# Summing the states of a selective scan: VectorE joins two states and adds the skip term, TensorE sums the rest

## The chip, the cores and the metric

The kernel runs on one core of a Trainium2 chip. The metric is the device time of one execution in microseconds; lower is better. The engines of the core run side by side, each through its own queue, and meet at semaphores: TensorE (PE, with its weight loads as PEld), VectorE (DVE), ScalarE (ACT), GpSimd (POOL) and SyncE (SP), which issues most of the DMAs.

## The reference

A block of three layers over x of 16 x 64 tokens, 512 wide, all in float32. Each adds to x.

```python
x = x + xattn(layernorm(x), ctx, ctx)          # 16 heads of 64, two tokens to a row; 512 context rows a batch
x = x + selective_scan_layer(layernorm(x))
x = x + moe(layernorm(x))                      # 16 experts, top 4, routing by groups

# the middle layer (D_INNER = 1024, 16 states)
x_inner = x @ x_proj_w.T
xc = silu(causal_conv4(x_inner) + conv_b)
B = x @ B_proj_w.T
C = x @ C_proj_w.T
delta = softplus(x @ dt_proj_w.T + dt_proj_b)
A = -exp(A_log)
def step(h, inp):
    x_t, dt, B_t, C_t = inp
    A_disc = exp(dt[:, :, None] * A[None])
    h = A_disc * h + dt[:, :, None] * B_t[:, None, :] * x_t[:, :, None]
    y_t = einsum('bds,bs->bd', h, C_t) + D[None, :] * x_t
    return h, y_t
y = scan(step) over the 64 tokens
return y @ out_proj_w.T
```

The change concerns `y_t`: the sum over the 16 states of state times C, plus the skip term D * x_t.

## The kernel before

The 16 batches are cut into four groups of 4 batches (256 tokens, two tiles of 128). The work of the groups is pipelined by hand: while group g+1 goes through cross attention on TensorE and ScalarE, VectorE runs the scan of group g. The order on every engine is the order in which the code is written; each engine waits on semaphores only.

The scan of a group has 16 states. For each state j VectorE does three passes over 128 x 2048 values: u times B (`L1360`), the scan itself (`L1363`), and state times C (`L1367`). ScalarE supplies the decay exp(delta*A) of each state (`scan_decay`, `L1111`) in one of three buffers `dA`, and state times C is written back over the decay. For groups 0 to 2 (`SUMMED`) TensorE then adds the 16 results in PSUM: `sum_state` multiplies each by the identity and accumulates in four banks (`y_bank`, `L684`), four 128x128x512 matmuls for a state, which the profile counts as eight instructions. The skip term D*x, kept in `th_tmp` (a part of the buffer `queries_ctx`), is the first of these accumulations (`start_sum`, `L678`), and ScalarE computes it (`y_start`, `L1080`). Group 3 adds its states on VectorE (`L1370`, `L1374`), beside the first wave of experts; the change leaves it as it is.

Places that the prediction speaks of, in the order of one turn from group g to g+1:

- At the end of attention of group g+1 come its projections (`L777`); VectorE does the convolution (`conv`, `L1323`) interleaved with the last state of group g, then `scan_inputs` (`L1331` waits for ScalarE's tanh, `L1337` for its softplus logarithm `L1067`).
- TensorE sums the last two states after its projections, transposes a normed tile (`L581`), and waits for `copy_sum`: ScalarE copies the four sums from PSUM (`L1088`), for groups 0 and 1 behind the softplus logarithm, for group 2 ahead of it. Then comes the output projection (`out_proj`, `L795`), whose result VectorE adds to x (`add_tiles`, `L1305`).
- VectorE goes on with the states 0 and 1 of the next group. TensorE does the query projection (`L633`), the key bias (`L639`), the skip pass (`L678`), for groups 0 and 1 the transposes and router logits of the expert layer (`L581`, `L601`), and the context queries (`L663`), which ScalarE copies over `queries_ctx` (`L964`) in turn with the decays of states 2 to 5. VectorE routes (`route`, from `L1404`, which waits for the logits' exponential on ScalarE, `L923`) and goes on with state 2.
- The scores follow (`L696`, `L705`, `L717`), with one state summed in each of the eight attention units.

A decay buffer is free for state n+3 when TensorE has summed state n:

```python
elif j < NS - 1:
    act.wait_ge(state_summed, n - NDEC + 1)
```

## Time and profile before

| what | value |
|---|---|
| median of 3 runs | 1291.8 us (1289.04 to 1298.3) |
| the profiled execution | 1291.31 us, span 1289.4 us, mean granted clock of TensorE 0.946 |
| TensorE busy | 1128.8 us (88%) |
| VectorE busy | 882.7 us (68%) |
| ScalarE busy | 623.6 us (48%) |
| sums on TensorE, `L684` | 384 instructions, 172.6 us |

The span is the time from the first to the last instruction of the profiled execution; 1.9 us lie around it. Busy shares are averages over stages that have different limits, so the timeline of each stage says more. A granted clock of 1.00 is 2.4 GHz, 0.50 is 1.2 GHz.

### The profile page before, as it was taken

How to read it: one execution, taken by the hardware profiler on the slowest of the kernel's cores; microseconds unless marked ns; L12 is line 12 of the kernel's file. 1: busy time of each engine (PE TensorE's matmuls, PEld its weight loads, DVE VectorE, ACT ScalarE, POOL GpSimd, SP SyncE). 2: the span in 40 equal slices, each digit the busy share in tenths (PEclk: the TensorE clock that was granted, in tenths of full speed). 3: DMA queues.
4: the chain of work that ended last, by engine and by line, in shares of the span. 5: the costliest groups of instructions: out<-in, count | busy, mean ns of one | idle time of the engine just before them, and what ended most of it. 6: DMA issues, size and time to landing. Idle time of an engine off the chain costs nothing.

```text
span 1289.4 us, 13313 instructions
## 1 busy us (share of the span) xinstructions
PE 1128.8 (88%) x4276; PEld 720.5 (56%) x4276; DVE 882.7 (68%) x954; ACT 623.6 (48%) x1378; POOL 134.2 (10%) x113
## 2 busy tenths in 40 slices
PE   5997879998999899999899998338999999999992
PEld 4885645764755676665477664314554445454451
DVE  1312579999678899977999995569999966133312
ACT  4542665673577466475756546224555422322220
POOL 0000111000000070000043000040000001133002
PEclk9997889999999899999999999569999999999997
DMA  8367567777500354500144140069999976999994
GB/s 290 115 212 297 209 213 236 245 247 258 190 8 18 95 179 126 157 9 17 50 129 148 44 149 6 9 241 321 377 378 365 366 276 214 379 379 407 411 362 130
DMA packets 115188, 266.27 MB, mean 207 GB/s; under 512 B 11280, under 2 KB 44208, under 8 KB 115120
## 3 DMA queue, kind: packets, MB, share of 16 engines
q1 hardware_dynamic: 99248, 207.22, 46.4%
q0 software_dynamic: 15872, 58.20, 11.8%
q8 instruction: 35, 0.57, 0.2%
q14 instruction: 33, 0.27, 0.1%
HBM read 197.07 MB, written 68.32 MB: 206 GB/s over the span
## 4 chain that ended last, share of the span: by engine, by line
PE 51%; DVE 32%; ACT 7%; DMA 5%; issue 3%; POOL 1%; SPq 1%; POOLq 0%; ACTq 0%; DVEq 0%
DVE state L1363 12%; PE bank L816 9%; PE bank L684 6%; PE bank L777 6%; PE bank L717 6%; DVE state L1360 6%; PE bank L696 5%; PE bank L837 4%; PE bank L795 3%; DMA queries_ctx<-in_xp_t 3%; PE bank L748 3%; DVE decay L1367 2%; DVE state L1370 2%; DVE y_acc L1374 2%; PE bank L633 2%
## 5 line engine op out<-in xcount | busy, mean ns | idle before, releaser
L1363 DVE TENSOR_TENSOR_SCAN state<-decay,state 128x2048 f32<-128x2048 f32 x64 | 283.0, 4422 | 18.1 <-ACT decay L1111 17.2
L816 PE MATMUL bank<-expert_w,block_x_t 128*128 128x512 f32 x496 | 225.8, 598 | 3.6 <-ACT block_x_t L1165 3.6
L684 PE MATMUL bank<-decay,params 128*128 128x512 f32 x384 | 172.6, 595 | 2.7 <-DVE decay L1367 2.7
L1652 POOL DMA_INDIRECT dispatched<-ffn_x,slot x32 | 74.1, 2316 | 684.2 <-DVE slot L1456 675.6
L816 PEld LDWEIGHTS bank<-expert_w,block_x_t 128*128 128x128 f32 x496 | 91.1, 194 | 94.7 <-issue 90.4
L1111 ACT ACTIVATE decay<-delta_even,params 128x256 f32<-128x256 f32 x256 | 107.2, 498 | 55.1 <-PE bank L684 52.9
L777 PE MATMUL bank<-normed_t,queries_ctx 128*128 128x256 f32 x512 | 117.1, 390 | 8.9 <-DMA queries_ctx<-in_xp_t 6.0
L717 PE MATMUL bank<-probs,ctx 128*128 128x256 f32 x512 | 117.9, 384 | 7.7 <-ACT probs L1010 7.7
L696 PE MATMUL bank<-ctx,queries_ctx 128*128 128x256 f32 x512 | 121.0, 393 | 1.2 <-issue 1.2
L1511 DVE SCALAR_TENSOR_TENSOR hidden<-hidden,bank 128x256 f32<-128x256 f32 x62 | 26.1, 421 | 137.8 <-ACT hidden L1169 123.0
L1111 ACT ACTIVATE decay<-delta_odd,params 128x256 f32<-128x256 f32 x256 | 106.2, 498 | 28.5 <-PE bank L684 25.1
L837 PE MATMUL bank<-expert_w,hidden_t 128*128 128x512 f32 x248 | 117.0, 594 | 2.9 <-ACT hidden_t L1179 2.9
L684 PEld LDWEIGHTS bank<-decay,params 128*128 128x128 f32 x384 | 71.7, 190 | 79.0 <-issue 74.1
L717 PEld LDWEIGHTS bank<-probs,ctx 128*128 128x128 f32 x512 | 98.0, 192 | 31.3 <-issue 10.0
L777 PEld LDWEIGHTS bank<-normed_t,queries_ctx 128*128 128x128 f32 x512 | 99.3, 196 | 27.3 <-DMA queries_ctx<-in_xp_t 7.8
L1367 DVE TENSOR_TENSOR decay<-state,bc_bcast 128x2048 f32<-128x2048 f32 x48 | 109.5, 2281 | 0.7
L696 PEld LDWEIGHTS bank<-ctx,queries_ctx 128*128 128x128 f32 x512 | 99.3, 198 | 16.6 <-issue 3.1
L1169 ACT ACTIVATE hidden<-bank 128x256 f32<-128x256 f32 x62 | 23.6, 381 | 146.8 <-PE bank L816 142.6
L837 PEld LDWEIGHTS bank<-expert_w,hidden_t 128*128 128x128 f32 x248 | 46.8, 190 | 61.1 <-issue 57.4
L1175 ACT ACTIVATE block_y<-bank 128x512 f32<-128x512 f32 x62 | 37.0, 597 | 81.8 <-PE bank L837 79.1
L1360 DVE TENSOR_TENSOR state<-u_even,bc_bcast 128x2048 f32<-128x2048 f32 x32 | 73.4, 2292 | 3.7 <-DMA bc_bcast<-bc_scratch 2.7
L1360 DVE TENSOR_TENSOR state<-u_odd,bc_bcast 128x2048 f32<-128x2048 f32 x32 | 73.3, 2290 | 0.8
(192 smaller groups left out, 1326.1 us busy)
## 6 DMA issues: line engine op xcount, KB each, us to landing
dispatched<-ffn_x POOLq DMA_DIRECT2D x38, 1024.0 KB, 5.6
expert_w<-in_eg_t SPq DMA_DIRECT2D x62, 512.0 KB
expert_w<-in_eu_t SPq DMA_DIRECT2D x62, 512.0 KB
expert_w<-in_ed_t SPq DMA_DIRECT2D x62, 512.0 KB
ctx<-in_ctx_t SPq DMA_DIRECT2D x32, 512.0 KB, 7.3
ctx<-in_ctx_n SPq DMA_DIRECT2D x32, 512.0 KB, 3.9
bc_bcast<-bc_scratch SPq DMA_DIRECT2D x64, 256.0 KB, 6.2
block_x<-dispatched SPq DMA_DIRECT2D x62, 256.0 KB
```

The lines of the kernel that those rows point to most:

```text
L684: mm = pe.matmul(y_bank[c][:, :], ident, dA[(g * NS + j) % NDEC][:, c * 512:(c + 1) * 512], start=False, stop=(j == NS - 1))
L696: mm = pe.matmul(o, QT[g][:, k, c, qb * P:(qb + 1) * P], ctxT[n % 2][:, c, :], start=(c == 0), stop=(c == DC - 1))
L717: mm = pe.matmul(b[:, cc * Q:(cc + 1) * Q], ctxN[n % 2][:, j, c * P:(c + 1) * P], probT[n % 2][:, j, :], start=(j == 0), stop=(j == KC - 1))
L748: mm = pe.matmul(b[hh * DH:(hh + 1) * DH, 0:GTS[g]], wv[:, c, h * DH:(h + 1) * DH], QT[g][:, :, c, h * TI:(h + 1) * TI], start=(c == 0), s ...
L777: mm = pe.matmul(b[:, kk * gt:(kk + 1) * gt], w[:, c, (k + kk) * P:(k + kk + 1) * P], xT[g][:, c, :], start=(c == 0), stop=(c == DC - 1))
L816: mm = pe.matmul(o, xbT[q % 2][:, c, :], w_gu[q % NW][:, :, c, :], start=(c == 0), stop=(c == DC - 1))
L837: mm = pe.matmul(bank[4 + q % 2][:, :], hidT[q % 2][:, c, :], w_dn[q % NW][:, c, :], start=(c == 0), stop=(c == IC - 1))
L1111: ins = act.activation(dA[n % NDEC][:, k * gt:(k + 1) * gt], dlt[g][:, k, :], ACT.Exp, scale=par[:, c:c + 1])
L1360: step(dve.tensor_tensor(h3, u[g], bs, ALU.mult))
L1363: dve.tensor_tensor_scan(h, dA[n % NDEC][:, 0:sw], h, 0.0, ALU.mult, ALU.add).then_inc(scan_rd, 1)
L1367: dve.tensor_tensor(hc, h3, cs, ALU.mult).then_inc(step_done, 1)
L1652: pool.indirect_dma_start(xd[WAVE_OF[c]], bass.IndirectOffsetOnAxis(slot[:, i:i + 1].bitcast(U32), 0), fx[:, t, :], None).then_inc(dispatc ...
```

## The change

VectorE gets two additions of 128 x 2048 values in each of the groups 0 to 2. `add_skip` adds the skip term into state 0's result, right behind the third pass of state 1; `join_states` adds the result of state 14 into that of state 15, behind the last convolution and ahead of `scan_inputs`. TensorE has no `start_sum`, and sums 15 states: state 0 (when the skip term is in it, with `start=True`), 1 to 13, and 15 (when joined). ScalarE's first copy over `queries_ctx` waits until the skip term has been read, and the decay buffer of state 14 is free when joined.

```diff
--- before.py
+++ after.py
@@ -102,6 +102,8 @@
 LEAD, TAIL, PRE = 4, 2, 2
 SCAN_PARTS = 4
 SUMMED = range(NGR - 1)
+JOINED = NS - 2
+PE_SUMS = [j for j in range(NS) if j != JOINED]
 NDEC = 3
 STATS_UNIT = 3
 
@@ -337,6 +339,8 @@
         scan_rd = sem("decay_read")
         step_done = sem("scan_step_done")
         state_summed = sem("state_summed")
+        skip_added = sem("skip_term_added")
+        joined = sem("state_joined")
         acc_rdy = sem("y_acc_copied")
         zero_rdy = sem("zero_rows_ready")
         cleared = sem("dispatch_rows_cleared")
@@ -639,8 +643,6 @@
                     mm = pe.matmul(b[0:H, 0:GTS[g]], par[:, C_BK + m * H:C_BK + (m + 1) * H], qT[g][:, m, :],
                                    start=(m == 0), stop=(m == DC - 1))
                 mm.then_inc(a_full, 1)
-                if g > 0:
-                    start_sum(g - 1)
                 if g >= 2:
                     ffn_logits(g - 2)
                 if g == 0:
@@ -671,18 +673,19 @@
                 pe.wait_ge(q_free, (g + 1) * QPAIRS)
                 pe.wait_ge(a_free, ja.n)
 
-            def start_sum(g):
-
-                pe.wait_ge(ys_rdy, g + 1)
-                for c in range(NBK * GTS[g] // 512):
-                    pe.matmul(y_bank[c][:, :], ident, th_tmp[g][:, c * 512:(c + 1) * 512], start=True, stop=False)
-
             def sum_state(g, j):
 
-                pe.wait_ge(step_done, g * NS + j + 1)
+                if j == JOINED:
+                    return
+                if j == 0:
+                    pe.wait_ge(skip_added, g + 1)
+                elif j == JOINED + 1:
+                    pe.wait_ge(joined, g + 1)
+                else:
+                    pe.wait_ge(step_done, g * NS + j + 1)
                 for c in range(NBK * GTS[g] // 512):
                     mm = pe.matmul(y_bank[c][:, :], ident, dA[(g * NS + j) % NDEC][:, c * 512:(c + 1) * 512],
-                                   start=False, stop=(j == NS - 1))
+                                   start=(j == 0), stop=(j == NS - 1))
                 mm.then_inc(state_summed, 1)
 
             def scores(g, k):
@@ -951,6 +954,8 @@
                 if g >= 2:
                     ffn_copy(g - 2)
                     ffn_logits(g - 2)
+                if g > 0:
+                    act.wait_ge(skip_added, g)
                 lead = list(range(2, LEAD + 2)) if g > 0 else []
                 if len(lead) > DC:
                     scan_decay(g - 1, lead.pop(0))
@@ -1083,7 +1088,7 @@
 
             def copy_sum(g):
 
-                act.wait_ge(state_summed, NS * (g + 1))
+                act.wait_ge(state_summed, len(PE_SUMS) * (g + 1))
                 for c in range(NBK * GTS[g] // 512):
                     ins = act.activation(acc_s[g][:, c * 512:(c + 1) * 512], y_bank[c][:, :], ACT.Copy)
                 ins.then_inc(acc_rdy, 1)
@@ -1093,8 +1098,10 @@
                 last, j = divmod(n - NDEC, NS)
                 if last not in SUMMED:
                     act.wait_ge(scan_rd, n - NDEC + 1)
+                elif j == JOINED:
+                    act.wait_ge(joined, last + 1)
                 elif j < NS - 1:
-                    act.wait_ge(state_summed, n - NDEC + 1)
+                    act.wait_ge(state_summed, len(PE_SUMS) * last + PE_SUMS.index(j) + 1)
                 else:
                     act.wait_ge(d_full, D_OUT[last])
 
@@ -1373,6 +1380,17 @@
                         dve.wait_ge(ys_rdy, g + 1)
                     dve.tensor_tensor(acc_s[g], acc_s[g], h, ALU.add).then_inc(step_done, 1)
                     dve.wait_ge(step_done, n + 1)
+
+            def add_skip(g):
+
+                h = dA[g * NS % NDEC][:, 0:NBK * GTS[g]]
+                dve.wait_ge(ys_rdy, g + 1)
+                dve.tensor_tensor(h, h, th_tmp[g], ALU.add).then_inc(skip_added, 1)
+
+            def join_states(g):
+
+                a, b = (dA[(g * NS + j) % NDEC][:, 0:NBK * GTS[g]] for j in (JOINED, JOINED + 1))
+                dve.tensor_tensor(b, b, a, ALU.add).then_inc(joined, 1)
 
             def rank(out, v, n, tie, c):
 
@@ -1557,6 +1575,8 @@
                 for s in range(LEAD):
                     if s > 0:
                         scan_step(g, s)
+                    if s == 1:
+                        add_skip(g)
                     if s == 1 and g >= 1:
                         route(g - 1)
                 for k in range(NUS[g + 1]):
@@ -1592,6 +1612,7 @@
                     if k // 2 in range(SCAN_PARTS - 1):
                         scan_step(g, late[0], parts=(k // 2,))
                     conv(g + 1, k)
+                join_states(g)
                 scan_inputs(g + 1)
                 scan_step(g + 1, 0)
                 add_tiles(g)
```

Two places show how the rows stand. The line numbers of the changed kernel are a few higher. TensorE at the start of attention of group 1, before:

```order
L639 MATMUL bank<-q_t,params 8x256 [waits bankA_free]
L639 MATMUL bank<-q_t,params 8x256 x3
L678 MATMUL bank<-queries_ctx,params 128x512 [waits y_started]
L678 MATMUL bank<-queries_ctx,params 128x512 x3
L663 MATMUL bank<-q_t,attn_weights 128x256 [waits ctx_queries_copied,bankD_free]
L663 MATMUL bank<-q_t,attn_weights 128x256 x3
```

and with the change:

```order
L643 MATMUL bank<-q_t,params 8x256 [waits bankA_free]
L643 MATMUL bank<-q_t,params 8x256 x3
L665 MATMUL bank<-q_t,attn_weights 128x256 [waits ctx_queries_copied,bankD_free]
L665 MATMUL bank<-q_t,attn_weights 128x256 x3
L665 MATMUL bank<-q_t,attn_weights 128x256 [waits bankA_free]
```

The two rows of the skip pass (four matmuls) are gone from between the key bias and the context queries.

TensorE at the end of the projections of group 1, before:

```order
L777 MATMUL bank<-normed_t,queries_ctx 128x256 [waits bankA_free]
L777 MATMUL bank<-normed_t,queries_ctx 128x256 x7
L684 MATMUL bank<-decay,params 128x512 [waits scan_step_done]
L684 MATMUL bank<-decay,params 128x512 x3
L684 MATMUL bank<-decay,params 128x512 [waits scan_step_done]
L684 MATMUL bank<-decay,params 128x512 x3
L581 MATMUL bank<-params,normed 128x128 [waits bankA_free,norm_ready]
```

and with the change:

```order
L780 MATMUL bank<-normed_t,queries_ctx 128x256 [waits bankA_free]
L780 MATMUL bank<-normed_t,queries_ctx 128x256 x7
L687 MATMUL bank<-decay,params 128x512 [waits state_joined]
L687 MATMUL bank<-decay,params 128x512 x3
L585 MATMUL bank<-params,normed 128x128 [waits bankA_free,norm_ready]
```

One of the two sums is gone, and the other waits for the joined state.

VectorE at the same end of group 0 and at the start of the next group, with the change; the last convolution steps (`u_odd<-probs`), the join and `scan_inputs`:

```order
L1330 SCALAR_TENSOR_TENSOR u_odd<-probs,params,u_odd 128x256 [waits dve_step]
L1330 SCALAR_TENSOR_TENSOR u_odd<-probs,params,u_odd 128x256
L1393 TENSOR_TENSOR decay<-decay 128x2048
L1338 SCALAR_TENSOR_TENSOR queries_ctx<-queries_ctx,u_odd 128x2048 [waits tanh_ready]
L1344 SCALAR_TENSOR_TENSOR delta_odd<-delta_odd,queries_ctx 128x1024 [waits softplus_ready,dve_step]
```

and, further on, state 1 of group 1, the skip addition and the first instruction of routing:

```order
L1367 TENSOR_TENSOR state<-u_odd,bc_bcast 128x2048 [waits bc_in1,ffn_x_ready]
L1370 SCALAR_TENSOR_TENSOR state<-decay,state 128x2048 [waits decay_ready,dve_step]
L1374 TENSOR_TENSOR decay<-state,bc_bcast 128x2048 [waits decay_read]
L1388 TENSOR_TENSOR decay<-decay,queries_ctx 128x2048 [waits y_started,scan_step_done]
L1422 TENSOR_SCALAR route_score<-route_logits 128x32 [waits logits_ready]
```

Before, these places had no addition: `L1331` followed the convolution, and `L1404` (route_score) followed state times C directly.

## Rows read from the trace of the kernel before

**Rows 1.** The page: busy us, share, instructions; the chain by engine.

```profile
PE 1128.8 (88%) x4276; PEld 720.5 (56%) x4276; DVE 882.7 (68%) x954; ACT 623.6 (48%) x1378; POOL 134.2 (10%) x113
PE 51%; DVE 32%; ACT 7%; DMA 5%; issue 3%; POOL 1%; SPq 1%; POOLq 0%; ACTq 0%; DVEq 0%
```

**Rows 2.** Groups by line: busy us, mean ns, idle before and releaser.

```profile
L1367 DVE TENSOR_TENSOR decay<-state,bc_bcast 128x2048 f32<-128x2048 f32 x48 | 109.5, 2281 | 0.7
```

**Rows 3.** Timeline 178 to 189 us: start, duration, engine, instruction, idle before.

```profile
178.58 3.70 PE L678 MATMUL bank<-queries_ctx,params 128*128 128x512 f32 x8
...
179.02 2.29 DVE L1360 TENSOR_TENSOR state<-u_even,bc_bcast 128x2048 f32<-128x2048 f32 x1
188.71 4.42 DVE L1363 TENSOR_TENSOR_SCAN state<-decay,state 128x2048 f32<-128x2048 f32 x1 [7.40 <-ACT decay L1111]
...
183.39 2.06 ACT L964 ACTIVATE queries_ctx<-bank 128x512 f32<-128x512 f32 x4 [4.07 <-PE bank L663]
```

**Rows 4.** Timeline 354 to 365 us: TensorE, VectorE, ScalarE, end of group 0.

```profile
355.03 7.03 PE L684 MATMUL bank<-decay,params 128*128 128x512 f32 x16
361.90 1.04 PE L581 MATMUL bank<-params,normed 128*128 128x128 f32 x8
364.26 13.97 PE L795 MATMUL bank<-out_w,decay 128*128 128x512 f32 x32 [1.33 <-issue]
...
354.44 2.29 DVE L1331 SCALAR_TENSOR_TENSOR queries_ctx<-queries_ctx,u_odd 128x2048 f32<-128x2048 f32 x1 [3.98 <-ACT queries_ctx L1072]
...
359.56 2.00 ACT L1067 ACTIVATE queries_ctx<-queries_ctx 128x1024 f32<-128x1024 f32 x2
362.10 2.06 ACT L1088 ACTIVATE decay<-bank 128x512 f32<-128x512 f32 x4 [0.54 <-PE bank L684]
```

**Rows 5.** Timeline 378 to 396 us: VectorE, TensorE; one row of 819 us.

```profile
378.27 0.69 DVE L1305 TENSOR_TENSOR x_tokens<-x_tokens,bank 128x512 f32<-128x512 f32 x1 [0.94 <-PE bank L795]
389.09 2.29 DVE L1367 TENSOR_TENSOR decay<-state,bc_bcast 128x2048 f32<-128x2048 f32 x1
395.79 0.18 DVE L1404 TENSOR_SCALAR route_score<-route_logits 128x32 f32<-128x32 f32 x1 [4.41 <-ACTq L925]
...
393.47 1.93 PE L601 MATMUL bank<-gate_weights,probs 128*128 128x16 f32 x16 [0.88 <-ACTq L915]
...
819.53 3.56 PE L601 MATMUL bank<-gate_weights,route_scratch 128*128 128x16 f32 x16 [0.82 <-ACTq L915]
```

**Rows 6.** Timeline 780 to 794 us: TensorE, VectorE, ScalarE, last summed group.

```profile
781.53 7.03 PE L684 MATMUL bank<-decay,params 128*128 128x512 f32 x16
...
780.95 2.29 DVE L1331 SCALAR_TENSOR_TENSOR queries_ctx<-queries_ctx,u_odd 128x2048 f32<-128x2048 f32 x1 [3.98 <-ACT queries_ctx L1072]
793.14 1.23 DVE L1337 SCALAR_TENSOR_TENSOR delta_odd<-delta_odd,queries_ctx 128x1024 f32<-128x1024 f32 x1 [9.90 <-ACT queries_ctx L1067]
...
788.60 2.06 ACT L1088 ACTIVATE decay<-bank 128x512 f32<-128x512 f32 x4 [3.85 <-PE bank L684]
```

**Rows 7.** TensorE after waits, and a stretch (busy, granted clock, DMA).

```profile
291.12 3.72 PE L717 MATMUL bank<-probs,ctx 128*128 128x256 f32 x16 [2.32 <-ACT probs L1010]
...
431.54 1.12 PE L705 MATMUL bank<-params,probs 128*128 128x128 f32 x4 [3.99 <-ACT probs L996]
432.45 5.97 PE L696 MATMUL bank<-ctx,queries_ctx 128*128 128x256 f32 x16
446.55 3.62 PE L696 MATMUL bank<-ctx,queries_ctx 128*128 128x256 f32 x16
...
644.18 0.66 PE L705 MATMUL bank<-params,probs 128*128 128x128 f32 x4 [3.99 <-ACT probs L996]
644.67 5.31 PE L696 MATMUL bank<-ctx,queries_ctx 128*128 128x256 f32 x16
...
723.03 5.41 PE L717 MATMUL bank<-probs,ctx 128*128 128x256 f32 x16 [1.92 <-ACT probs L1010]
...
431.00:437.00 6.00, 5.46 (x15) 4.57 (x16) 5.86 (x6) 3.35 (x10) 0.00 (x0) 0.50 0.25 62
```

## The prediction

> **What bounds the kernel now.** I read the page first. TensorE is busy 88% of the span and VectorE 68%, but the chain that ended last gives TensorE 51% and VectorE 32% [rows 1]: the two take turns. The engine from which work is taken and the one to which it is given both stand on the chain, so busy time cannot decide. I therefore went through the timeline turn by turn, and looked at which wait ends last at each place that the change touches. There are three turns (end of group g, start of attention of the next), for g = 0, 1, 2, and one more start, of the first attention that has sums beside it (176 to 190 us). In the middle of an attention stage nothing is changed: one state goes through each unit as before, so what a stage gains or loses is fixed at its ends. The first such stage follows TensorE's chain, the second and third VectorE's.
>
> **What is taken away and added.** A pass over one state is eight instructions. Sixteen of them take 7.03 us and eight 3.70 [rows 3, 4], so their pitch is about 0.429 us and a pass costs TensorE 3.43 us. Two passes in each of three groups are 6 x 3.43 = 20.6 us of TensorE. An addition on VectorE has the shape of state times C, 2281 ns [rows 2], and with its issue takes 2.33 us; six make 14.0 us. Neither sum is the answer. Five places follow.
>
> **1. Start of the first summed attention: 2.0 us gained.** The skip pass stands on the chain: it starts at 178.58, and ScalarE's copies begin at 183.39 after 4.07 us of waiting [rows 3]. Without the pass they could begin at 183.39 - 3.63 = 179.76. But they now wait for the skip addition. VectorE starts it where today state 2's first pass starts, 179.02 [rows 3], and ends it at 181.35. So the copies start 183.39 - 181.35 = 2.04 us earlier. State 2 on VectorE moves back by 2.33 us, which costs nothing, as its scan waits 7.40 us for the decay that ScalarE makes behind those copies [rows 3]; that decay moves forward with them. Everything queued behind the waiting copy on ScalarE (decays 2 to 5) moves the same way. Bounds: 0.2 us gained if TensorE's new wait here, about 1.9 us between its first context queries and the copied ones, costs a spell at the low clock (below); 3.6 us if the wait were free.
>
> **2. The join: nothing on VectorE.** VectorE waits 3.98 us for ScalarE's tanh before `L1331` at 354.44, and the same in the last turn at 780.95 [rows 4, 6]. The join needs 2.33 of these 3.98 us. It ends 1.65 us before the tanh, that is about 352.8, and TensorE comes to the sum at 355.03 [rows 4]; so nobody waits for it. Without that cover it would cost 2.33 us a turn.
>
> **3. One sum less at the end of groups 0 and 1: 0.5 us each.** Today the two sums run to about 362.06, and ScalarE's copies of the sum start at 362.10 after a wait of 0.54 [rows 4]. ScalarE's logarithm ends at 361.56, so with TensorE ready 3.43 us earlier ScalarE is late next, and the output projection starts 0.54 us earlier, at 363.72. The other 2.9 us turn into a longer wait of TensorE: the transposes end at 361.90 + 1.04 - 3.43 = 359.51, and the wait before `L795` grows from 1.33 [rows 4] to 4.2 us.
>
> **What that wait does to the clock.** In this trace a TensorE wait of 3.99 us is followed by a granted clock of 0.50, that is 1.2 GHz, at 431 to 437 us. The sixteen instructions behind it take 5.97 us, where they take 3.62 at 2.4 GHz; those behind an equal wait, from 644.67, take 5.31, and those behind one of 1.92 us, at 723.03, take 5.41. A wait of 2.32 us before 291.12 is followed by 3.72 for sixteen, no loss [rows 7]. So short waits sometimes lower the clock, and the longest of about 4 us did. I charge the new wait with L = 1.9 us, between 1.7 and 2.4 from these rows and nearer the smaller ones; bounds 0 and 2.8 (2.35 plus the slow transposes ahead, 1.12 us for four instructions [rows 7]).
>
> The Trainium skill, page "TensorE: Matmul & The Clock Gate", section "Loop structure matters more than you think", speaks against this change: a long wait between bursts of matmuls sends the array to its low clock, and the next burst runs slow. The 3.99 us row agrees and the 2.32 us row shows a wait that was free. Taken strictly, for every wait, the rule would charge place 1 as well and the total gain would be 4.4 us; without it 10.7.
>
> **4. No skip pass in the turns to groups 1 and 2: 0.4 us each, place 3 included.** Here the router logits come behind the skip pass. VectorE ends state 1 at 389.09 + 2.29 = 391.38 and waits 4.41 us for them, until 395.79 [rows 5]. Two things decide the new start of routing. VectorE: its work before hangs on the output projection (the second tile is added at 378.27 after a wait for TensorE [rows 5]), so it ends at 391.38 - 0.54 + 1.9 = 392.74, and with the skip addition at 395.07. The logits: 395.79 - 0.54 + 1.9 - 3.43 = 393.72, if their sixteen instructions take 1.93 us; at the low clock, as at 819 us, they take 3.56 [rows 5], and it is 395.35. Without the dense pass ahead of them I expect the latter. The later of the two is 395.35: 0.44 us gained. From there VectorE's chain carries it through the stage. Bounds: with no loss of clock VectorE decides, 391.38 - 0.54 + 2.33 = 393.17, 2.6 us gained; with L = 2.8 the logits decide, 0.5 us lost. ScalarE's copies wait for the skip addition at these two places too, but behind them VectorE routes for 8 us before it needs the next decay, so that is covered.
>
> **5. The last turn: 3.4 us gained.** For group 2 the copies of the sum come ahead of the logarithm. ScalarE waits 3.85 us for them until 788.60, and VectorE then until 793.14 for the logarithm, 9.90 us [rows 6]. The sums start at 781.53; with one pass less the copies start 3.43 us earlier, and 0.42 us of ScalarE's wait is left, so the whole of it counts. The join, behind `conv` and ahead of 780.95, is done in time. What follows (group 3's state 0, routing, dispatch, experts) is one chain of waits and moves as a whole. Bounds: 3.4 and 0, if the beginning of the expert phase were held by something that doesn't move; I found no such row.
>
> **Sum.** 2.0 + 2 x 0.4 + 3.4 = 6.3 us. From 1291.31 us this gives 1285.0. The median of the runs, 1291.8, is 0.5 us above the profiled execution, within their spread of 9 us, so I leave it at **1285 us**.
>
> **Rivals.**
> - *The clock holds in the new waits.* For it: 2.32 us without a loss [rows 7]. Against: the two new waits are 4.2 us, and both rows of 3.99 lost. Then 2.04 + 2 x 2.62 + 3.43 = 10.7 us, 1280.6. If besides one of the low spells of today (1.7 to 2.4 us each, before 432, 645 and 723 us [rows 7]) falls away because the work has moved, some 13 us, 1278.5.
> - *The gains stop at the ends of the stages.* The first start loses its 2.0 us to a low spell and the two turns come out at zero or slightly below, at L = 2.8. Then 0.2 - 1.0 + 3.4 = 2.6 us: 1288.7.
> - *Slower: more low spells.* The place is TensorE's short waits in and around attention: 2.32 us at 291, the new 1.9 at the first start, and the like at the end of the second stage, which are free today. With all the gains of 10.7 us, three further spells of 2.4 and three of 2.8 (the two new waits, the first start) cost 15.6, and the kernel ends 5 us slower, 1296. It decides once the losses together pass 10.7 us. Against it: the dense sums that stand between the scores are all kept.
> - *The change doesn't do what it says.* The order of instructions shows it does; it can't come out at no change for that reason. VectorE as the new bound everywhere would need the six additions, 14.0 us, in the open; the waits of 3.98 and 4.41 us [rows 4, 5] stand at five of the six.
>
> **Chances.** Forecast, 1283 to 1287.5: 0.50. Clock holds, 1279 to 1283: 0.22; with a spell less besides, below 1279: 0.09. Gains stop at the ends, 1287.5 to 1291.5: 0.13. Slower than before: 0.06. A range of 1279 to 1291 leaves out the outer two, and some of the fourth for the spread of the runs. A measurement of this kernel tells about 1% from no change: below 1278.9 is faster, 0.10; above 1304.7 slower, 0.02; between them 0.88.
>
> **What would show it.** In the new profile: VectorE's wait before `L1331`'s counterpart about 1.6 us in place of 3.98, in all three turns; a TensorE wait of about 4.2 us before the output projections of groups 0 and 1, with a granted clock of 0.50 behind it; ScalarE's wait for the last sums 0.4 in place of 3.85; the wait of 4.41 before routing below 0.5 behind the skip addition. Wrong would be: a full clock behind the 4.2 us (then nearer 1281), VectorE waiting for the skip term of ScalarE, or a last turn whose 3.4 us don't arrive at the end of the experts.

## The result and the profile after

The kernel with the change takes 1285.35 us (median of 20 runs, 1277.22 to 1290.05) against 1291.07 us (20 runs, 1286.46 to 1298.3) before: a ratio of 0.995, 95% interval 0.9934 to 0.9966, that is 6.5 us less, with 4.4 to 8.5 us as its interval. That is under the 1% that a measurement of this kernel is taken to tell from no change, but the interval excludes zero. The forecast was 1285.

The profiled execution of the change took 1277.22 us (span 1275.3, granted clock 0.943). It is the fastest of the 20, 8 us below their median, so its distance of 14.1 us to the profiled execution of before is not what the change is worth. I compare distances between two marks of one trace, and come back to the rest at the end of this section.

The page of the change, busy us and instructions by engine, and the chain by engine:

```profile
PE 1112.0 (87%) x4228; PEld 710.1 (56%) x4228; DVE 895.9 (70%) x960; ACT 623.4 (49%) x1378; POOL 134.1 (11%) x113
PE 55%; DVE 28%; ACT 7%; DMA 5%; issue 3%; POOL 1%; SPq 1%; POOLq 0%; ACTq 0%; DVEq 0%
```

48 instructions are gone from TensorE and 6 are new on VectorE; TensorE is busy 16.8 us less and VectorE 13.2 us more than in [rows 1]. Neither figure resembles the 6.5 us.

**First start (place 1).** The timeline of the change, 177 to 190 us, in place of [rows 3]:

```profile
177.82 2.01 PE L665 MATMUL bank<-q_t,attn_weights 64*128 64x256 f32 x16
178.29 2.29 DVE L1388 TENSOR_TENSOR decay<-decay,queries_ctx 128x2048 f32<-128x2048 f32 x1
180.62 2.06 ACT L969 ACTIVATE queries_ctx<-bank 128x512 f32<-128x512 f32 x4 [2.07 <-DVE decay L1388]
181.75 2.21 PE L665 MATMUL bank<-q_t,attn_weights 64*128 64x256 f32 x16 [1.93 <-ACT queries_ctx L969]
185.94 4.42 DVE L1370 TENSOR_TENSOR_SCAN state<-decay,state 128x2048 f32<-128x2048 f32 x1 [3.15 <-ACT decay L1118]
```

ScalarE's copies now wait for VectorE's skip addition (`L1388`) and no longer for TensorE. They start at 180.62, 2.77 us earlier than in [rows 3]. TensorE's key bias ahead of them starts at 175.99 in place of 176.76, so 0.77 of that was there already: 2.00 us are gained. The scan of state 2 still waits 3.15 us, so the addition ahead of it cost VectorE nothing. TensorE waits 1.93 us and loses no clock behind it (2.21 us, as before). In three of the experiments below the same place gained nothing; the last section has the rows.

**End of group 0 (places 2 and 3).** The timeline, 343 to 373 us, in place of [rows 4] and the first of [rows 5], TensorE, then VectorE, then ScalarE:

```profile
347.82 3.60 PE L687 MATMUL bank<-decay,params 128*128 128x512 f32 x8
351.25 1.04 PE L585 MATMUL bank<-params,normed 128*128 128x128 f32 x8
356.40 16.40 PE L798 MATMUL bank<-out_w,decay 128*128 128x512 f32 x32 [4.11 <-issue]
...
343.18 2.28 DVE L1393 TENSOR_TENSOR decay<-decay 128x2048 f32<-128x2048 f32 x1
347.24 2.29 DVE L1338 SCALAR_TENSOR_TENSOR queries_ctx<-queries_ctx,u_odd 128x2048 f32<-128x2048 f32 x1 [1.78 <-ACT queries_ctx L1077]
353.52 1.23 DVE L1344 SCALAR_TENSOR_TENSOR delta_odd<-delta_odd,queries_ctx 128x1024 f32<-128x1024 f32 x1 [3.99 <-ACT queries_ctx L1072]
372.84 0.69 DVE L1312 TENSOR_TENSOR x_tokens<-x_tokens,bank 128x512 f32<-128x512 f32 x1 [3.35 <-PE bank L798]
...
354.26 2.04 ACT L1093 ACTIVATE decay<-bank 128x512 f32<-128x512 f32 x4
```

The join (`L1393`) lies in the wait for tanh: 1.78 us are left of 3.98, and 1.78 and 1.77 in the other two turns. The sum starts at 347.82 and waits for nobody. ScalarE's copies of the sum (`L1093`) follow the logarithm without a wait; the time that TensorE saves has become its own wait of 4.11 us before the output projection. Measured from the tanh mark (`L1331` before, `L1338` now), that projection starts at +9.16 us in place of +9.82, but takes 16.40 us in place of 13.97. In the second turn it is the same:

```profile
567.41 16.72 PE L798 MATMUL bank<-out_w,decay 128*128 128x512 f32 x32 [4.06 <-ACT decay L1093]
```

Stretches of the change (length, then busy time of PE, PEld, DVE, ACT, POOL, granted clock, DMA share, GB/s) show why:

```profile
355.00:356.40 1.40, 0.00 (x1) 0.03 (x1) 1.40 (x2) 1.40 (x4) 0.00 (x0) 0.50 0.00 0
351.00:357.00 6.00, 1.89 (x10) 1.30 (x9) 3.45 (x3) 5.97 (x10) 0.00 (x0) 0.79 0.00 0
357.00:361.00 4.00, 4.00 (x6) 1.53 (x5) 3.74 (x4) 3.94 (x8) 0.00 (x0) 0.50 0.00 0
361.00:365.00 4.00, 4.00 (x10) 1.74 (x10) 2.99 (x1) 4.00 (x11) 0.00 (x0) 0.96 0.00 0
365.00:370.00 5.00, 5.00 (x13) 2.19 (x12) 4.41 (x3) 4.69 (x10) 0.00 (x0) 1.00 0.01 4
```

The granted clock is 0.50, 1.2 GHz, already in the last 1.4 us of the wait and stays there until shortly after 361 us, nearly 5 us into the projection; from 365 us on it is 1.00, 2.4 GHz. The reader sees it in the counts too: 6 instructions in the 4 us from 357, then 13 in the 5 us from 365. Nearly 5 us at half the clock lose about half of that. The loss is 16.40 - 13.97 = 2.43 us here and 16.72 - 14.00 = 2.72 in the second turn.

**Turn to group 1 (place 4).** 384 to 391 us, in place of the rest of [rows 5]:

```profile
385.97 2.29 DVE L1388 TENSOR_TENSOR decay<-decay,queries_ctx 128x2048 f32<-128x2048 f32 x1
388.18 0.17 DVE L1422 TENSOR_SCALAR route_score<-route_logits 128x32 f32<-128x32 f32 x1
...
384.86 1.93 PE L605 MATMUL bank<-gate_weights,probs 128*128 128x16 f32 x16 [0.82 <-ACTq L918]
...
388.30 2.06 ACT L969 ACTIVATE queries_ctx<-bank 128x512 f32<-128x512 f32 x4 [1.28 <-DVE decay L1388]
```

Routing follows the skip addition at once; its wait of 4.41 us is gone. The logits' sixteen instructions take 1.93 us, full clock, and ScalarE's exponential of them is done 1.2 us before VectorE asks for it. ScalarE's copies wait 1.28 us for the skip addition, and VectorE's next scan, at 399.09, still waits for no decay, as forecast. From the tanh mark to routing it is 388.18 - 347.24 = 40.94 us in place of 395.79 - 354.44 = 41.35, and 41.23 in place of 41.34 in the second turn: 0.41 and 0.11 us gained.

**Last turn (place 5).** 770 to 782 us, in place of [rows 6]:

```profile
771.22 3.60 PE L687 MATMUL bank<-decay,params 128*128 128x512 f32 x8
...
770.64 2.29 DVE L1338 SCALAR_TENSOR_TENSOR queries_ctx<-queries_ctx,u_odd 128x2048 f32<-128x2048 f32 x1 [1.77 <-ACT queries_ctx L1077]
779.40 1.23 DVE L1344 SCALAR_TENSOR_TENSOR delta_odd<-delta_odd,queries_ctx 128x1024 f32<-128x1024 f32 x1 [6.47 <-ACT queries_ctx L1072]
...
774.86 2.06 ACT L1093 ACTIVATE decay<-bank 128x512 f32<-128x512 f32 x4 [0.42 <-PE bank L687]
```

From the tanh mark to `L1344` it is 8.76 us in place of 12.19: 3.43 us gained. It arrives at the next mark, the start of routing in this last turn: 39.09 us from tanh in place of 42.53.

**The sum.** 2.00 + 0.41 + 0.11 + 3.43 = 5.95 us at the places of the change, each read in one profile, against 6.5 (4.4 to 8.5) by the ratio and 5.7 by the medians. The other 8 us between the two profiled executions are not at these places. The largest part is the projection weights of group 0, which arrive by DMA when they arrive; before, then with the change (timeline of TensorE):

```profile
323.73 12.70 PE L777 MATMUL bank<-normed_t,queries_ctx 128*128 128x256 f32 x48 [4.95 <-DMA queries_ctx<-in_xp_t]
```

```profile
318.60 10.63 PE L780 MATMUL bank<-normed_t,queries_ctx 128*128 128x256 f32 x48 [1.04 <-DMA queries_ctx<-in_xp_t]
```

That is 3.91 us of waiting, and the 48 instructions behind it take 2.07 us less. In the profiles of the eight experiments below the same wait is 5.27, 5.83, 1.93, 6.20, 4.96, 2.70, 5.43 and 2.81 us, in no relation to their edits; a comparison of two profiled totals would have credited it to the change. This wait lies behind place 1, so these profiles don't show that all of the 2.00 us of place 1 gets past it. What is left besides lies in the middle of the stages (from routing to the next tanh mark 1.18 and 1.41 us less in the second and third, 1.7 us more in the first for a low spell at 288 us) and in the ends of the program; the last section comes back to it.

### The profile page after: what moved, and what is told of

The parts are those of the page before. It is cut to its first block, busy times and chain, and to the rows that moved or that the text cites. A ratio compares the mean times of both kernels' runs of the same rounds, so it can differ in the third digit from the quotient of the medians.

```text
span 1275.3 us, 13226 instructions
## 1 busy us (share of the span) xinstructions
PE 1112.0 (87%) x4228; PEld 710.1 (56%) x4228; DVE 895.9 (70%) x960; ACT 623.4 (49%) x1378; POOL 134.1 (11%) x113
## 4 chain that ended last, share of the span: by engine, by line
PE 55%; DVE 28%; ACT 7%; DMA 5%; issue 3%; POOL 1%; SPq 1%; POOLq 0%; ACTq 0%; DVEq 0%
PE bank L819 11%; DVE state L1370 10%; PE bank L687 7%; PE bank L699 6%; PE bank L720 6%; PE bank L840 6%; PE bank L780 6%; DVE state L1367 5%; PE bank L798 4%; DVE decay L1374 3%; PE bank L751 3%; ACT decay L1118 2%; DMA bc_bcast<-bc_scratch 2%; DMA queries_ctx<-in_xp_t 2%; PE bank L809 2%
## 5 line engine op out<-in xcount | busy, mean ns | idle before, releaser
L1370 DVE TENSOR_TENSOR_SCAN state<-decay,state 128x2048 f32<-128x2048 f32 x64 | 283.0, 4421 | 12.1 <-ACT decay L1118 11.2
L687 PE MATMUL bank<-decay,params 128*128 128x512 f32 x360 | 165.6, 605 | 6.3 <-DVE decay L1374 6.3
L720 PE MATMUL bank<-probs,ctx 128*128 128x256 f32 x512 | 121.3, 392 | 7.5 <-ACT probs L1015 7.5
L699 PE MATMUL bank<-ctx,queries_ctx 128*128 128x256 f32 x512 | 116.4, 382 | 1.2 <-issue 1.2
L687 PEld LDWEIGHTS bank<-decay,params 128*128 128x128 f32 x360 | 68.5, 194 | 78.8 <-issue 70.3
L699 PEld LDWEIGHTS bank<-ctx,queries_ctx 128*128 128x128 f32 x512 | 96.0, 192 | 15.4 <-issue 3.1
```

The source lines that it names most:

```text
L687: mm = pe.matmul(y_bank[c][:, :], ident, dA[(g * NS + j) % NDEC][:, c * 512:(c + 1) * 512], start=(j == 0), stop=(j == NS - 1))
L699: mm = pe.matmul(o, QT[g][:, k, c, qb * P:(qb + 1) * P], ctxT[n % 2][:, c, :], start=(c == 0), stop=(c == DC - 1))
L720: mm = pe.matmul(b[:, cc * Q:(cc + 1) * Q], ctxN[n % 2][:, j, c * P:(c + 1) * P], probT[n % 2][:, j, :], start=(j == 0), stop=(j == KC - 1))
L1370: dve.tensor_tensor_scan(h, dA[n % NDEC][:, 0:sw], h, 0.0, ALU.mult, ALU.add).then_inc(scan_rd, 1)
```

## The experiments

Theory A is the one of the prediction: the gain is made at five places; at the ends of groups 0 and 1 the join only lengthens a TensorE wait, and the low clock behind that wait eats what the dropped skip pass gives. Theory B: the clock behind those waits doesn't matter (it would be low anyway, or VectorE decides), and the small gain comes from the additions on VectorE being partly in the open. Each experiment was timed beside the kernel before (1289.38 us beside the first four experiments, 1289.25 beside the others, 26 runs each); its ratio is to that kernel. The change itself was not timed again beside them, so it is compared through the two ratios. Diffs are against the kernel with the change. "Turn" is the distance from the tanh mark to the start of routing, in one profile of each kernel: 41.35, 41.34 and 42.53 us before, 40.94, 41.23 and 39.09 with the change.

### Skip addition without the join

```diff
-PE_SUMS = [j for j in range(NS) if j != JOINED]
+JOINED_GROUPS = ()
+PE_SUMS = [[j for j in range(NS) if j != JOINED or g not in JOINED_GROUPS] for g in range(NGR)]
...
-                join_states(g)
+                if g in JOINED_GROUPS:
+                    join_states(g)
```

> Only the skip addition is moved to VectorE; all 16 states are summed on TensorE. Theory by places (each edit is worth what the wait that ends last gives back): 2.0 us at the first start and about 2.1 in each of the two turns, since both sums fill TensorE's time before the output projection and its wait stays at 1.3 us with a full clock; 6.2 us in all, about as much as the whole change, 1285. From ScalarE's tanh (VectorE's scan inputs) to the start of routing 39.3 us instead of 41.35 before and 40.9 with the whole change. Rival (TensorE's removed passes count alike, 5.7 us for six): half the gain, 1288, and the same distance as with the whole change.

1283.25 us (10 runs), ratio 0.9966 (0.9945 to 0.9988). Turns 39.17, 39.16, 42.53. TensorE, end of group 0:

```profile
363.49 13.97 PE L799 MATMUL bank<-out_w,decay 128*128 128x512 f32 x32 [1.33 <-issue]
```

The wait and the length of before return, and the turns to groups 1 and 2 gain 2.18 us each in place of 0.41 and 0.11. So the skip addition alone is worth 2.2 us in each of these turns. The last turn gains nothing: its 3.43 us belong to the join alone. The first start, forecast at 2.0 us, gained nothing in this profile; 2 x 2.18 us are the ratio's 4.4 us (1.5 to 7.1), while the medians give 6.1, near the expected 6.2.

### Join without the skip addition

```diff
+                if g > 0:
+                    start_sum(g - 1)
...
-                if j == 0:
-                    pe.wait_ge(skip_added, g + 1)
-                elif j == JOINED + 1:
+                if j == JOINED + 1:
                     pe.wait_ge(joined, g + 1)
...
-                    if s == 1:
-                        add_skip(g)
```

> Only states 14 and 15 are joined on VectorE; the skip term is a pass of TensorE again. Theory by places: in the turns to groups 1 and 2 the output projection starts 0.5 us earlier but runs 2.4 us longer behind a wait of 4.1 us, so routing starts 1.9 us later in each; the last turn gains 3.4. Together 0.4 us lost, 1291.5, no difference from the kernel before; the output projection takes 16.4 us in both turns instead of 13.97. Rival (passes count alike): 1288.

1291.7 us (12 runs), ratio 1.0011 (0.999 to 1.0031). Turns 43.15, 43.19, 39.09. TensorE at the end of group 0 and before routing of the next, and VectorE's wait there:

```profile
362.26 16.43 PE L804 MATMUL bank<-out_w,decay 128*128 128x512 f32 x32 [4.10 <-issue]
393.93 1.93 PE L605 MATMUL bank<-gate_weights,probs 128*128 128x16 f32 x16 [0.88 <-ACTq L924]
...
396.25 0.18 DVE L1426 TENSOR_SCALAR route_score<-route_logits 128x32 f32<-128x32 f32 x1 [4.42 <-ACTq L934]
```

Alone, the join makes each of the two turns 1.8 us longer (the projection starts 0.66 us earlier and takes 2.46 longer) and gives 3.44 us back in the last. That sums to nothing, as measured. Set beside these turns, the full change's 40.94 and 41.23 are 2.21 and 1.96 us shorter: the skip addition is worth nearly the same with the join as without it, and it is the join that costs 1.8. Theory B has no place for a turn that becomes longer by an addition that ends before anyone waits for it.

### Join in the last group alone

```diff
-PE_SUMS = [j for j in range(NS) if j != JOINED]
+JOINED_GROUPS = (2,)
+PE_SUMS = [[j for j in range(NS) if j != JOINED or g not in JOINED_GROUPS] for g in range(NGR)]
```

> The skip addition in all three groups, the join only in group 2. Theory by places: 2.0 + 2 x 2.1 + 3.4 = 9.6 us, 1281.5, faster than the whole change although TensorE has two passes more; TensorE's wait before the output projections of groups 0 and 1 is 1.3 us and they take 14.0 us. Rival (passes count alike, four of six): 1287.3.

1278.7 us (6 runs), ratio 0.9919 (0.9893 to 0.9945). Turns 39.18, 39.16, 39.09. TensorE, end of groups 0 and 1:

```profile
360.81 13.97 PE L799 MATMUL bank<-out_w,decay 128*128 128x512 f32 x32 [1.33 <-issue]
569.91 14.00 PE L799 MATMUL bank<-out_w,decay 128*128 128x512 f32 x32 [1.28 <-ACT decay L1094]
```

By the places 2.0 + 2.17 + 2.18 + 3.44 = 9.8 us, if the first start gives the 2.0 us of the change's profile; in this run's own profile it gave none, and the sum is 7.7. Measured are 10.4 (7.1 to 13.8). Against the change the turns to groups 1 and 2 are 1.76 and 2.07 us shorter; the two ratios, 0.9919 and 0.995, differ by about 4 us, with intervals that overlap a little.

### Filler matmuls in the new wait

The join stays in all groups. TensorE issues four matmuls into the projection's bank before it waits for the sum; what they write is overwritten and never read.

```diff
                 for t in range(NTS[g]):
                     b = job_d()
+                    if g < 2 and t == 0:
+                        for _ in range(4):
+                            pe.matmul(b[:, :], ident, ow[:, 0, :], start=True, stop=True)
+                        pe.wait_ge(*ready)
```

> The whole change, and four matmuls (128x128x512, out_w under the identity) into the bank that the output projection then overwrites, in TensorE's wait of 4.1 us ahead of the output projections of groups 0 and 1; their result is not used. If the wait lowers the clock: the projections take 14.0 us instead of 16.4 and 16.7, each turn gives 2.2 us more, about 1281. If something else made them longer (the copies of the sum, the banks), they stay at 16.4 and the time at 1285.4 or above.

1281.0 us (11 runs), ratio 0.9934 (0.9912 to 0.9956). Turns 38.49, 38.49, 39.09. TensorE, with a stretch over the wait that is left (granted clock 1.00):

```profile
359.02 3.60 PE L798 MATMUL bank<-out_w,params 128*128 128x512 f32 x8
361.00:363.00 2.00, 1.62 (x4) 0.38 (x2) 1.97 (x3) 2.00 (x5) 0.00 (x0) 1.00 0.00 0
363.24 14.00 PE L801 MATMUL bank<-out_w,decay 128*128 128x512 f32 x32 [0.62 <-ACT decay L1096]
```

This is the cleanest of the eight: order, data and the arrival of the sum are those of the change, and only the idle time is filled. The projection takes 14.00 us in place of 16.40 and 16.72, and the turns are 2.45 and 2.74 us shorter, the loss of the clock measured above to 0.02. It shows that the wait costs through the clock. In the total it is less clear: 8.5 us (5.7 to 11.3) below the kernel before, which by the intervals can't be told from the change's 6.5. With 2.0 us at the first start its places would give 11.2 us; but in its own profile that start gained nothing (last section), which leaves about 9.

### Skip addition ahead of state 1

The addition is moved forward to stand right behind state 0, into a stretch in which VectorE waits for TensorE.

```diff
             scan_step(0, 0)
+            add_skip(0)
...
-                    if s == 1:
-                        add_skip(g)
...
                 scan_step(g + 1, 0)
+                if g + 1 in SUMMED:
+                    add_skip(g + 1)
                 add_tiles(g)
```

> The whole change, with the skip addition placed right behind state times C of state 0 (before the output projection's tiles are added) instead of behind state 1. Theory by places: at the first start ScalarE's copies no longer wait for VectorE, the full 3.6 us are gained, 1.6 more than with the change; in the two turns the addition lies in VectorE's wait for the output projection (3.35 us in the change's trace), so the logits decide, and tanh to routing is 39.9 us instead of 40.9 to 41.2. Together 3.7 us better than the change, 1281.5. Rival: VectorE is full there and the place of one addition makes no difference, 1285.

1279.54 us (9 runs), ratio 0.992 (0.9892 to 0.9948), that is 10.3 us. Turns 38.94, 39.19, 39.09. ScalarE's first copies, then VectorE's second tile and the start of routing in the turn to group 1, then TensorE:

```profile
177.34 2.06 ACT L969 ACTIVATE queries_ctx<-bank 128x512 f32<-128x512 f32 x4 [0.50 <-PE bank L665]
...
373.19 0.69 DVE L1312 TENSOR_TENSOR x_tokens<-x_tokens,bank 128x512 f32<-128x512 f32 x1 [0.16 <-PE bank L798]
387.52 0.18 DVE L1422 TENSOR_SCALAR route_score<-route_logits 128x32 f32<-128x32 f32 x1 [1.24 <-ACTq L928]
...
357.74 15.41 PE L798 MATMUL bank<-out_w,decay 128*128 128x512 f32 x32 [4.10 <-issue]
```

The addition fills most of the 3.35 us that VectorE waited before `L1312`; the logits become late instead, by 1.24 us, and the first copies wait for TensorE alone (from the key bias to the copies 3.06 us, where it is 6.63 before and 4.63 with the change). About 1 us of each turn is not the edit's, and is what the turns came out below the expected 39.9: behind the same waits of 4.10 and 4.06 us the projections lost only 1.44 and 1.70 us this time (15.41 and 15.70 us). The clock's price varies even where the wait doesn't.

### A second addition beside the join

The join is preceded by another addition of its shape, whose result nobody reads.

```diff
                 a, b = (dA[(g * NS + j) % NDEC][:, 0:NBK * GTS[g]] for j in (JOINED, JOINED + 1))
+                dve.tensor_tensor(hs_[:, 0:NBK * GTS[g]], a, a, ALU.add)
                 dve.tensor_tensor(b, b, a, ALU.add).then_inc(joined, 1)
```

> The whole change, and a second addition of the size of the join ahead of it, whose result (in the state buffer, which is free then) is not used: it prices VectorE's time at the join. Theory of waits: 1.78 us are left before the tanh in the change's trace, and behind it stands a wait of 3.99 for the logarithm; the extra 2.33 us use up the first and 0.55 of the second, and cost nothing, 1285. Rival (VectorE bounds the turns, its added time counts): 2.33 us in each of three turns, 1292. What the prediction wrote (the cover is 3.98 us and ends there) would give 0.55 in each turn, 1287.

1284.94 us (12 runs), ratio 0.9967 (0.9945 to 0.9989), not to be told from the change's 0.995 (0.9934 to 0.9966), where the three times 2.33 us that the rival adds would have shown. VectorE, end of group 0:

```profile
350.70 2.29 DVE L1338 SCALAR_TENSOR_TENSOR queries_ctx<-queries_ctx,u_odd 128x2048 f32<-128x2048 f32 x1
356.63 1.23 DVE L1344 SCALAR_TENSOR_TENSOR delta_odd<-delta_odd,queries_ctx 128x1024 f32<-128x1024 f32 x1 [3.65 <-ACT queries_ctx L1072]
```

The first wait is used up (`L1338` is now 0.34 us late), and the second, before `L1344`, has shrunk from 3.99 to 3.65. Nothing behind it moves: the turns read 40.52, 40.87 and 38.74 because their mark itself stands about 0.34 us late, and with that added they are those of the change within 0.1 us. Two waits in a row, 1.78 and 3.99 us with the change, act as one cover, and not two. Of the second only 0.34 us was used here; that it would cover all of its 3.99 us was not tested.

### Both remedies, and the copy ahead of the logarithm

Filler matmuls in groups 0 and 1, and the early skip addition for group 0 alone:

```diff
+                        for _ in range(4):
+                            pe.matmul(b[:, :], ident, ow[:, 0, :], start=True, stop=True)
...
             scan_step(0, 0)
+            add_skip(0)
...
-                    if s == 1:
+                    if s == 1 and g >= 1:
                         add_skip(g)
```

> The filler matmuls of the earlier experiment, and the skip addition of group 0 alone right behind state times C of state 0; in groups 1 and 2 it stays behind state 1, since with a full clock the output projection leaves VectorE only a short wait there. Theory by places: 3.6 at the first start, 2.86 in each of two turns, 3.4 in the last, 12.8 us below the kernel before, 1277.5; tanh to routing 38.5. Rival (the gains overlap): as with the filler alone, 1281.

1278.98 us (6 runs), ratio 0.9915 (0.9883 to 0.9948). Turns 38.50, 38.50, 39.08; ScalarE's first copies wait 0.51 us for TensorE. Expected were 1277.5 and 12.8 us; the ratio gives 11.0 (6.7 to 15.1). With the version that joins in the last group alone (0.9919) and the early skip addition (0.992) it has the lowest ratio here, some 0.3% under the change's. The three can't be told apart, and each of their intervals overlaps that of the change a little.

The other way to close TensorE's wait is to give ScalarE the copies of the sum before the logarithm, in all groups:

```diff
-                if g == NGR - 1:
+                if g > 0:
                     copy_sum(g - 1)
                 softplus_ln(g)
-                if 0 < g < NGR - 1:
-                    copy_sum(g - 1)
```

> The whole change, with ScalarE's copies of the sum ahead of the softplus logarithm in the turns to groups 1 and 2 too, as in the last. TensorE's wait before the output projection falls from 4.1 to about 2.2 us, which may hold the clock, but the logarithm and VectorE's scan inputs come 2.4 us later. Theory by places: the output projection ends 5 us sooner and no longer decides; VectorE's state 0 does, 2.3 us later, so its tiles are added about 1 us sooner than with the change: tanh to routing near 40, about 1283. Rival (what TensorE waits for is what counts): 4 us a turn, 1277.

1283.02 us (12 runs), ratio 0.9951 (0.9932 to 0.9971). Turns 40.47, 40.59, 39.09. TensorE and VectorE, end of group 0, and TensorE's query projection behind it:

```profile
353.66 13.97 PE L798 MATMUL bank<-out_w,decay 128*128 128x512 f32 x32 [1.33 <-issue]
...
356.04 1.23 DVE L1342 SCALAR_TENSOR_TENSOR delta_odd<-delta_odd,queries_ctx 128x1024 f32<-128x1024 f32 x1 [6.47 <-ACT queries_ctx L1072]
...
375.32 5.29 PE L637 MATMUL bank<-normed_t,attn_weights 128*128 128x256 f32 x16 [4.24 <-ACT q_t L951]
```

The wait ahead of the output projection is short, its clock full, it starts 2.8 us earlier, and yet only 0.5 and 0.6 us of the turns are gained: now VectorE waits 6.47 us for the logarithm, 2.48 more, and state 0 with all behind it is late. So are the tiles that VectorE adds to x, and with them ScalarE's copies of the queries. TensorE waits 4.24 us for these in the middle of the query projection, and the sixteen instructions behind that wait take 5.29 us in place of 3.62, at a granted clock of 0.50 at first. The gain has moved into two other waits, one of them with a low clock of its own.

## Why the prediction came out right, point by point

| step | predicted | measured |
|---|---|---|
| 1, first start | 2.0 us (bounds 0.2 and 3.6) | 2.00; in the experiments' profiles -0.1 to 3.0 |
| 2, wait before tanh's use | about 1.6 us left | 1.78, 1.78, 1.77 |
| 3, projection starts earlier | 0.54 us | 0.66 |
| 3, TensorE's wait | 4.2 us, clock 0.50 behind it | 4.11 and 4.06, clock 0.50 |
| 3, L, the clock's loss | 1.9 us (1.7 to 2.4; bounds 0, 2.8) | 2.43 and 2.72 |
| 4, logits | 3.56 us, low clock | 1.93, full clock |
| 4, turns to groups 1 and 2 | 0.44 us each | 0.41 and 0.11 |
| 5, last turn | 3.4 us | 3.43 |
| sum | 6.3 us | 5.95; by the ratio 6.5 |

**The mechanism held.** That a pass of 3.43 us can be dropped at five places and count in full at one was read from which wait ended last there, and the two half changes separate it: the skip addition gives 2.2 us in each of two turns and nothing in the last, the join takes 1.8 twice and gives 3.4 once. One reading is loose: the two durations named for a pass, 7.03 and 3.70 us, differ by 3.33; the 3.43 that the sum uses is what the last turn measured.

**Place 1 hit its number partly by luck.** The forecast took VectorE's place relative to TensorE from one profile. In the profile of the change it was the same. In three experiments with the same order of instructions there the skip addition came 0.4 to 0.6 us later, TensorE waited 2.35 to 2.49 us and not 1.93, and the clock fell: nothing was gained, as in the bound of 0.2 us. In two others it came earlier and 2.9 and 3.0 us were gained.

**Two terms of place 4 were off, and in part cancel.** The loss L was put at 1.9 us, nearer the smaller spells of [rows 7], and came out at 2.43 and 2.72 us. The two rows of a nearly equal wait, 3.99 us, were there: one lost 2.8 us (5.97 + (1.12 - 0.66) in place of 3.62), the other 1.7. Their mean, 2.25, would have been nearer. But the size itself varies: behind the same wait the experiments lost 1.44 to 2.71 us. On the other side, the logits were expected at the low clock because at 819 us they are, and weren't. With 1.93 us they end before VectorE does, and VectorE decides: 391.38 - 0.54 + 1.9 + 2.33 = 395.07, a gain of 0.72 with the L of the prediction, and of 0.2 with 2.43. The measured 0.41 has besides 0.12 us of the earlier projection and an addition that takes 2.21 us and not 2.33 from its start to that of routing. So the 0.41 us of the first turn is near the forecast by two errors of 0.5 and 0.3 us against each other; in the second turn, with a loss of 2.72, they don't cancel, and 0.11 us is left of 0.44.

**The cover of the join was read too small.** "Without that cover it would cost 2.33 us a turn" is wrong: the doubled addition fills the whole wait before tanh's use and costs nothing, since 3.65 us of the wait for the logarithm stand behind it. It had no part in the sum. Shown is that much: 0.34 us beyond the first wait were free.

**The rivals.** The clock held in neither of the two new waits, so the 10.7 us of that rival didn't come. The filler experiment shows its mechanism: with the clock held each of the two turns gains 2.86 us, where the rival reckoned 2.62. Slower by more low spells: in the attention stages of the profiled execution there are six in place of four, and counted against full clock they cost 9.7 us in place of 7.9. Two of the six are early in the stages, and the waits behind them are 2.60 us where there were 3.99. With the 5.15 us of the two new waits that is 7 us more of low clock, nowhere near the 15.6 us of the rival; whether the change brings the two further ones isn't shown (last section). The Trainium skill, page "TensorE: Matmul & The Clock Gate", section "Loop structure matters more than you think", says that bursts of matmuls with long waits between them run at the low clock. For waits of 4 us the runs agree: all 17 waits of 3.99 to 4.26 us in the attention stages and turns of the ten profiles were followed by the low clock, at a price of 1.4 to 2.8 us. Applied to every wait it would have been wrong at place 1 of the change, where 1.93 us cost nothing, and right there in three experiments, with waits of 2.35 to 2.49 us.

## What to carry to other kernels

Work taken from an engine that then waits for something else is not saved, it is turned into idle time, and on TensorE idle time has a price of its own: look at what is late next before moving work, and remove a pass only where the engine is the one waited for (here the last turn and the starts, not the ends of groups 0 and 1). Where a wait of some 4 us can't be avoided and dense work follows, a few matmuls with unread results in that wait shortened the two turns by 2.45 and 2.74 us in the profile; in the total the version can't be told from the change. Waits of one engine that follow each other with little between them work as one cover; look at the next wait before saying what an added instruction costs. And a gain that hangs on which of two engines comes first by less than a microsecond should be read in more than one profile.

## What the runs showed of the hardware

**The first start differs from profile to profile.** The distance from TensorE's key bias to the first instruction behind its wait for the first probabilities (`L705` before, `L708` with the change) is 37.70 us before and in the experiment with the join alone, and 35.69 us with the change: the 2.0 us. Five experiments have the order of the change at this place. With the skip addition alone, with the join in the last group and with the filler the distance is 37.77, 37.78 and 37.80 us; with the second addition and with the copy first it is 34.78 and 34.71. Where the skip addition is early it is 34.13 twice. TensorE, filler, then second addition:

```profile
180.71 3.15 PE L665 MATMUL bank<-q_t,attn_weights 64*128 64x256 f32 x16 [2.49 <-ACT queries_ctx L972]
...
179.50 2.21 PE L665 MATMUL bank<-q_t,attn_weights 64*128 64x256 f32 x16 [1.02 <-ACT queries_ctx L969]
```

Behind the waits of 2.35, 2.37 and 2.49 us the granted clock falls to 0.50 (in the filler's profile from 182 to 184 us) and the sixteen instructions take 3.09 to 3.15 us; behind 0.94 to 1.93 us they take 2.21. So place 1 is worth between nothing and 3 us by where VectorE stands relative to TensorE, and with the addition moved forward both profiles have the full 3.6. With that spread in place of the 2.00 us, the places of the change sum to 3.9 to 6.9 us.

**The same short wait is sometimes free and sometimes not.** TensorE's waits in the attention stages of the change (timeline; the instructions behind a wait are sixteen or, for `L687`, eight):

```profile
405.90 5.26 PE L687 MATMUL bank<-decay,params 128*128 128x512 f32 x8 [3.14 <-DVE decay L1374]
...
424.10 0.66 PE L708 MATMUL bank<-params,probs 128*128 128x128 f32 x4 [2.60 <-ACT probs L1001]
424.59 3.62 PE L699 MATMUL bank<-ctx,queries_ctx 128*128 128x256 f32 x16
500.37 5.41 PE L720 MATMUL bank<-probs,ctx 128*128 128x256 f32 x16 [1.93 <-ACT probs L1015]
```

At full clock the eight of `L687` take 3.60 to 3.70 us and sixteen 3.62 to 3.72. The wait of 1.93 us that was free at 510 us before costs 1.7 us here. In the ten profiles, that wait at the end of the second and third stage (1.92 to 2.32 us) was followed by the low clock 15 times in 20, and the like one in the first stage (1.84 to 2.32 us) 5 times in 10. Of the waits of 3.99 or 4.00 us in the stages every one was, 7 of 7. What decides between the short ones stays open: no experiment was made on it.

**Where an early spell is avoided, the next wait is longer.** At the start of the second and third stage the waits before `L687` cost 1.4 us or more in 13 cases of 20 (405.90 here). The next wait was then 2.60 us, free in 8 of them and followed by a loss of about 1.6 us in 5. In the 7 cases where the first was free, the next wait was 3.99 or 4.00 us, as in [rows 7], and cost 1.7 to 2.8 us. From routing to the next tanh mark the third stage takes 172.50 to 172.53 us in the four profiles with the early spell avoided (the kernel before, the skip addition alone, the join in the last group, both remedies), and 170.8 to 171.5 us in the six others. So in the third stage the early spell costs the stage less than the late one. In the second stage the picture is less clean: 171.0 to 171.6 us in the three profiles with the early spell avoided, 170.0 to 170.4 in five of the others, but 171.8 and 173.6 in the last two, where the wait of 2.60 us cost as well. The two stages of the change both had the early spell, the two of before neither, which is most of the 1.2 and 1.4 us of the two profiled executions. Whether the change makes the early spell likelier, and so gains something in the stages that the prediction took for unchanged, one profile for each kernel can't tell; the interval of 4.4 to 8.5 us around the 5.95 of the places leaves room for it.

**The spread of the runs has places that can be named.** The runs of one kernel differ by 6 to 14 us. In the ten profiles the wait for the projection weights is 1.04 to 6.20 us, and the 48 matmuls behind it take 10.63 to 13.68; from the start of routing in the last turn to the end of the span it is 464.5 to 473.6 us. Each of these two places, the first with wait and matmuls together, differs by more than the whole change.
